# Order of the last output products and the engines of the final layer norm in a decoder layer on eight cores

## What was changed

The low and the high part of the hidden features now have four buffers in place of two. TensorE makes the down products of tiles 0 to 9 as before, but those of tiles 10 to 13 only after the gate and up products of tile 13: tiles 10 to 12 for batches 0 and 1, tile 13 for batches 0 and 1, then all four tiles for batch 2 and all four for batch 3. VectorE adds the residual of batches 1 and 3, GpSimd that of batches 0 and 2. The normalisation is done in the order 1, 0, 3, 2: VectorE makes a shift of minus mean times the reciprocal deviation, and ScalarE applies it with the scale in one activation.

```diff
--- before.py
+++ after.py
@@ -1605,6 +1605,9 @@
         TILES = FFN // P
         PIECES = 3
         STAGES = 4
+        HOLD = 4
+        ADDED_BY_POOL = (0, 2)
+        NORMED = (1, 0, 3, 2)
 
 
         WEIGHTS = []
@@ -1624,14 +1627,15 @@
         ds = sb("ds", [SEQ, HID], F32)
         act_g = sb("act_g", [P, 2, TOK], F32)
         hid = sb("hid", [P, 2, TOK], F32)
-        hid_h = sb("hid_h", [P, 2, TOK], F32R)
-        hid_l = sb("hid_l", [P, 2, TOK], F32R)
+        hid_h = sb("hid_h", [P, HOLD, TOK], F32R)
+        hid_l = sb("hid_l", [P, HOLD, TOK], F32R)
         stats = sb("stats", [SEQ, BATCH, 6], F32)
         mv = sb("mv", [SEQ, BATCH, 2], F32)
         ve = sb("ve", [SEQ, BATCH], F32)
         rstd = sb("rstd", [SEQ, BATCH], F32)
         minus_half = sb("minus_half", [SEQ, 1], F32)
         eps = sb("eps", [SEQ, 1], F32)
+        shift = sb("shift", [SEQ, BATCH], F32)
 
         ps_g = ctx.enter_context(nc.psum_tensor("f_ps_g", [P, 2, 512], F32))
         ps_u = ctx.enter_context(nc.psum_tensor("f_ps_u", [P, 2, 512], F32))
@@ -1652,11 +1656,12 @@
         down_done = sem("down_done")
         y_full = sem("y_full")
         y_scaled = sem("y_scaled")
-        y_added = sem("y_added")
+        y_added = [sem(f"y_added{i}") for i in range(2)]
         stats_done = sem("stats_done")
         mv_done = sem("mv_done")
         ve_done = sem("ve_done")
         const_done = sem("const_done")
+        shift_done = sem("shift_done")
         rstd_done = sem("rstd_done")
         out_done = sem("out_done")
         out_sent = sem("out_sent")
@@ -1709,8 +1714,8 @@
             with sp.Else():
                 for n in range(STAGES, len(WEIGHTS)):
                     load_weights(n)
-            for b in range(BATCH):
-                sp.wait_ge(out_done, b + 1)
+            for n, b in enumerate(NORMED):
+                sp.wait_ge(out_done, n + 1)
                 sp.dma_start(y_out[b], y[:, b, :]).then_inc(out_sent, 16)
             sp.wait_ge(out_sent, 16 * BATCH)
 
@@ -1739,26 +1744,52 @@
                     features(ps_g[:, tile % 2, 0:TOK], tile, 0).then_inc(g_full, 1)
                     features(ps_u[:, tile % 2, 0:TOK], tile, 1).then_inc(u_full, 1)
 
+                def output(tile, b):
+                    w_high, w_low = high(KINDS[2], tile), lows[:, tile % 2, 2, :]
+                    tokens = slice(b * SEQ, (b + 1) * SEQ)
+                    first, last = tile == 0, tile == TILES - 1
+                    nc.tensor.matmul(ps_y[0:SEQ, b, :], hid_h[:, tile % HOLD, tokens], w_high, start=first, stop=False)
+                    if low:
+                        nc.tensor.matmul(ps_y[0:SEQ, b, :], hid_h[:, tile % HOLD, tokens], w_low, start=False, stop=False)
+                    done = nc.tensor.matmul(ps_y[0:SEQ, b, :], hid_l[:, tile % HOLD, tokens], w_high, start=False, stop=last)
+                    if last:
+                        done.then_inc(y_full, 1)
+                    return done
+
                 def outputs(tile):
-                    w_high, w_low = weights(tile, 2)
+                    weights(tile, 2)
                     pe.wait_ge(hid_split, tile + 1)
                     for b in range(BATCH):
-                        tokens = slice(b * SEQ, (b + 1) * SEQ)
-                        first, last = tile == 0, tile == TILES - 1
-                        nc.tensor.matmul(ps_y[0:SEQ, b, :], hid_h[:, tile % 2, tokens], w_high, start=first, stop=False)
-                        if low:
-                            nc.tensor.matmul(ps_y[0:SEQ, b, :], hid_h[:, tile % 2, tokens], w_low, start=False, stop=False)
-                        done = nc.tensor.matmul(ps_y[0:SEQ, b, :], hid_l[:, tile % 2, tokens], w_high, start=False, stop=last)
-                        if last:
-                            done.then_inc(y_full, 1)
-                    if not last:
+                        done = output(tile, b)
+                    if tile < TILES - 1:
                         done.then_inc(down_done, 1)
 
-                for tile in range(TILES + 1):
-                    if tile < TILES:
-                        hidden(tile)
-                    if tile > 0:
+                if low:
+                    for tile in range(TILES + 1):
+                        if tile < TILES:
+                            hidden(tile)
+                        if tile > 0:
+                            outputs(tile - 1)
+                    return
+
+                held = range(TILES - HOLD, TILES)
+                for tile in range(TILES):
+                    hidden(tile)
+                    if 0 <= tile - 1 < TILES - HOLD:
                         outputs(tile - 1)
+                for tile in held[:-1]:
+                    weights(tile, 2)
+                    pe.wait_ge(hid_split, tile + 1)
+                for b in range(2):
+                    for tile in held[:-1]:
+                        output(tile, b)
+                weights(TILES - 1, 2)
+                pe.wait_ge(hid_split, TILES)
+                for b in range(2):
+                    output(TILES - 1, b)
+                for b in range(2, BATCH):
+                    for tile in held:
+                        output(tile, b)
 
             with pe.If(some_low(pe)):
                 tiles(True)
@@ -1779,6 +1810,9 @@
                 nc.scalar.activation(act_g[:, tile % 2, :], ps_g[:, tile % 2, 0:TOK], ACT.Silu, scale=gs[:, tile:tile + 1]).then_inc(g_act, 1)
                 for n in made_ready_after(tile):
                     make_ready(n)
+            for n, b in enumerate(NORMED):
+                act.wait_ge(shift_done, n + 1)
+                nc.scalar.activation(y[:, b, :], y[:, b, :], ACT.Identity, bias=shift[:, b:b + 1], scale=rstd[:, b:b + 1]).then_inc(out_done, 1)
 
         @block.vector
         def _(dve):
@@ -1801,21 +1835,35 @@
                     nc.vector.scalar_tensor_tensor(hid[:, i, :], ps_u[:, i, 0:TOK], us[:, tile:tile + 1], act_g[:, i, :],
                                                    ALU.mult, ALU.mult).then_inc(hid_done, 1)
                     dve.wait_ge(hid_done, tile + 1)
-                    if tile >= 2:
-                        dve.wait_ge(down_done, tile - 1)
-                    nc.vector.tensor_copy(hid_h[:, i, :], hid[:, i, :]).then_inc(hid_high, 1)
+                    if tile >= HOLD:
+                        dve.wait_ge(down_done, tile - HOLD + 1)
+                    j = tile % HOLD
+                    nc.vector.tensor_copy(hid_h[:, j, :], hid[:, i, :]).then_inc(hid_high, 1)
                     dve.wait_ge(hid_high, tile + 1)
-                    nc.vector.tensor_tensor(hid_l[:, i, :], hid[:, i, :], hid_h[:, i, :].bitcast(F32), ALU.subtract).then_inc(hid_split, 1)
+                    nc.vector.tensor_tensor(hid_l[:, j, :], hid[:, i, :], hid_h[:, j, :].bitcast(F32), ALU.subtract).then_inc(hid_split, 1)
+
+            def scale(b):
+                dve.wait_ge(y_full, b + 1)
+                nc.vector.tensor_tensor(y[:, b, :], ps_y[0:SEQ, b, :], ds[:, :], ALU.mult).then_inc(y_scaled, 1)
+
+            def add(b):
+                dve.wait_ge(y_scaled, b + 1)
+                nc.vector.tensor_tensor(y[:, b, :], y[:, b, :], x2[:, b, :], ALU.add).then_inc(y_added[1], 1)
 
             def statistics(b):
-                dve.wait_ge(y_added, b + 1)
+                if b in ADDED_BY_POOL:
+                    dve.wait_ge(y_added[0], ADDED_BY_POOL.index(b) + 1)
+                else:
+                    dve.wait_ge(y_added[1], b // 2 + 1)
+                n = NORMED.index(b)
                 nc.vector.bn_stats(stats[:, b, :], y[:, b, :]).then_inc(stats_done, 1)
-                dve.wait_ge(stats_done, b + 1)
+                dve.wait_ge(stats_done, n + 1)
                 nc.vector.bn_aggr(mv[:, b, :], stats[:, b, :]).then_inc(mv_done, 1)
 
-            def norm(b):
-                dve.wait_ge(rstd_done, b + 1)
-                nc.vector.tensor_scalar(y[:, b, :], y[:, b, :], mv[:, b, 0:1], rstd[:, b:b + 1], ALU.subtract, ALU.mult).then_inc(out_done, 1)
+            def shifted(b):
+                n = NORMED.index(b)
+                dve.wait_ge(rstd_done, n + 1)
+                nc.vector.tensor_scalar(shift[:, b:b + 1], mv[:, b, 0:1], rstd[:, b:b + 1], -1.0, ALU.mult, ALU.mult).then_inc(shift_done, 1)
 
             dve.wait_ge(scale_in, 32)
             with dve.If(some_low(dve)):
@@ -1823,29 +1871,44 @@
             with dve.Else():
                 tiles(False)
             dve.wait_ge(ds_in, 16)
-            for b in range(BATCH + 2):
-                if b < BATCH:
-                    dve.wait_ge(y_full, b + 1)
-                    nc.vector.tensor_tensor(y[:, b, :], ps_y[0:SEQ, b, :], ds[:, :], ALU.mult).then_inc(y_scaled, 1)
-                if 0 <= b - 1 < BATCH:
-                    statistics(b - 1)
-                if b >= 2:
-                    norm(b - 2)
+            scale(0)
+            scale(1)
+            add(1)
+            statistics(1)
+            statistics(0)
+            shifted(1)
```

(35 more changed lines are left out.)

## The program it belongs to

```python
def _layernorm(x, axis=-1, eps=1e-05):
    m = jnp.mean(x, axis=axis, keepdims=True)
    v = jnp.var(x, axis=axis, keepdims=True)
    return (x - m) / jnp.sqrt(v + eps)

gate = _dequant_linear(x, gate_wq, gate_scale)      # 512 -> 1792
up = _dequant_linear(x, up_wq, up_scale)
h = jax.nn.silu(gate) * up
ffn = _dequant_linear(h, down_wq, down_scale)       # 1792 -> 512
x = _layernorm(x + ffn, axis=-1)
```

## Baseline

| what | value |
|---|---|
| time, median of 3 runs | 598.25 us (594.66 to 599.97) |
| the profiled execution's own time | 603.81 us |
| its span, slowest core (core 1) | 602.0 us |
| spans of the eight cores | 584.1 to 602.0 us |
| granted TensorE clock of the slowest core | 0.944 |
| PE, DVE, ACT, POOL busy | 87%, 56%, 48%, 25% |
| first down product of tile 12, of tile 13 | 585.32 us, 587.31 us |

### One profiled run, no edit

The page is one execution under the profiler, slowest core; times in us unless marked ns, Lnnn a source line. Parts: engine busy times, 40 slices in busy tenths (PEclk is TensorE's granted clock), DMA queues, the critical chain, the costliest instruction groups (busy, mean ns, idle before and its releaser), DMA issues. The chain is left out here.

```text
span 602.0 us, 8693 instructions; the slowest of 8 cores (584.1 to 602.0 us)
## 1 busy us (share of the span) xinstructions
PE 522.3 (87%) x3161; PEld 357.3 (59%) x3161; DVE 334.2 (56%) x594; ACT 286.6 (48%) x463; POOL 149.9 (25%) x180
## 2 busy tenths in 40 slices
PE   2779898699898867999999999999999697499991
PEld 2777666577666635555565555555565343488880
DVE  2434355443376673887787777887885002233335
ACT  3310554534343120467776777667776582132220
POOL 1230676876556427010001000100000000000005
PEclk9789999999898997999999999999999797699997
DMA  8680364474752617937275464817211200241201
GB/s 188 146 264 4 100 203 135 142 147 124 138 174 80 107 47 125 124 88 143 56 108 103 85 106 85 138 43 140 66 54 37 31 1 1 88 140 52 54 0 54
DMA packets 35080, 59.01 MB, mean 98 GB/s; under 512 B 9929, under 2 KB 20874, under 8 KB 35034
## 3 DMA queue, kind: packets, MB, share of 16 engines
q1 hardware_dynamic: 29418, 48.18, 36.1%
q10 hardware_dynamic: 5616, 10.23, 7.1%
HBM read 49.10 MB, written 9.19 MB: 97 GB/s over the span
## 5 line engine op out<-in xcount | busy, mean ns | idle before, releaser
L1409 ACT ACTIVATE c_prob<-c_ps_st 120x800 f32<-120x800 f32 (+1 forms) x192 | 156.6, 838 | 86.7 <-PE c_ps_st L1319 79.5
L1439 DVE TENSOR_REDUCE c_pmax<-c_ps_mx 128x1 f32<-128x480 f32 (+1 forms) x252 | 150.6, 650 | 33.2 <-PE c_ps_mx L120 32.7
L1333 PE MATMUL c_ps_pv<-c_prob,vaug 120*17 120x400 f32 (+1 forms) x768 | 83.8, 509 | 0.4 <-ACT c_prob L1409 0.4
L967 POOL TENSOR_TENSOR e_cx_l<-e_cx_f,e_cx_h 128x480 fp32r<-128x480 f32 (+1 forms) x48 | 60.7, 1275 | 45.6 <-ACT e_cx_h L738 44.5
L1319 PE MATMUL c_ps_st<-c_qst,kst 128*120 128x400 f32 (+1 forms) x144 | 41.7, 384 | 5.3 <-DMA c_qst<-c_mrest_l 5.2
L1319 PEld LDWEIGHTS c_ps_st<-c_qst,kst 128*120 128x120 f32 (+1 forms) x144 | 23.6, 189 | 31.6 <-issue 13.9
L1319 PE MATMUL c_ps_st<-qst,kst 128*120 128x400 f32 (+1 forms) x144 | 40.4, 362 | 0.0
L1562 POOL CAST gate_h<-c_stage 128x512 fp32r<-128x512 int32 x12 | 7.4, 613 | 124.4 <-DMA c_stage<-gate 124.4
L120 PE MATMUL c_ps_mx<-kst,c_qst 96*128 96x480 f32 (+3 forms) x108 | 37.5, 399 | 0.1
L1801 DVE SCALAR_TENSOR_TENSOR f_hid<-f_ps_u,f_us,f_act_g 128x400 f32<-128x400 f32 x14 | 8.9, 634 | 48.7 <-PE f_ps_u L1731 48.7
L1319 PEld LDWEIGHTS c_ps_st<-qst,kst 128*120 128x120 f32 (+1 forms) x144 | 24.2, 182 | 18.0 <-issue 15.3
(11 more groups left out here) (223 smaller groups left out, 1091.0 us busy)
## 6 DMA issues: line engine op xcount, KB each, us to landing
e_cx_f<-ctxT SPq DMA_DIRECT2D x32, 240.0 KB, 3.5
kst<-kparts_scratch SPq DMA_DIRECT2D x36, 180.5 KB, 6.1
e_cx_f<-ctxT SPq DMA_DIRECT2D x16, 242.0 KB, 3.2
f_stage<-down SPq DMA_DIRECT2D x14, 256.0 KB, 2.6
c_stage<-gate ACTq DMA_DIRECT2D x13, 256.0 KB, 3.6
c_stage<-up ACTq DMA_DIRECT2D x13, 256.0 KB, 2.7
c_stage<-down ACTq DMA_DIRECT2D x13, 256.0 KB, 2.8
e_stage<-wqkv SPq DMA_DIRECT2D x6, 512.0 KB, 8.7
```

What stands on the lines that cost most here:

```text
L967: nc.gpsimd.tensor_tensor(cx_l[:, n % CX, 0:w], cx_f[:, n % CF, 0:w], cx_h[:, n % CX, 0:w].bitcast(F32), ALU.subtract).then_inc(cx_split, 1)
L1333: done = nc.tensor.matmul(ps_pv[32 * c:32 * c + VW, 0:REP * SEQ], vaug[0:KTN[k], b, k, GROUPS * part + c, :], prob[0:KTN[k], s % 2, c, :], ...
L1409: nc.scalar.activation(prob[0:KTN[k], s % 2, 2 * pair:2 * pair + 2, :], ps_st[0:KTN[k], pair, :, 0:REP * SEQ], ACT.Exp).then_inc(exp_done[ ...
L1439: nc.vector.reduce_max(out, scores, AX.X).then_inc(mx_read, 1)
```

## Expected

TensorE sets the pace until the last product, then a serial VectorE and GpSimd chain sets the end. That chain was to end near 597.0, about 1.4 us sooner than 598.45, with the store unchanged: forecast 596.8 us, range 593.5 to 600.0.

## On the chip

The kernel needs nearly the same time, 0.46% less.

| | before | after |
|---|---|---|
| time, median of 20 runs each | 598.04 us | 595.84 us |
| ratio, after to before | | 0.9954, 95% interval 0.9938 to 0.9971 |
| profiled execution's own time | 603.81 us | 594.6 us |
| span of its slowest core | 602.0 us (core 1) | 592.8 us (core 4) |

The ratio leaves out runs in which some cores had a lower clock and took longer, and the medians do not, so it is not their quotient. It is worth 2.7 us of 598 (1.7 to 3.7). The two profiled spans differ by 9.2 us, which is mostly spread: within the execution before, the cores' spans lay between 584.1 and 602.0 us. So the spans say little about a change of this size. Stretches within the last stage, read on all eight cores, say more.

What follows compares the result with a forecast made beforehand.

Steps and rivals of the forecast that it cites:

- the products cost the same wherever they stand: Down products on TensorE: 0.24 us for one product, so 32 held products take 7.6 us wherever they stand.
- the batches get a head start: Behind the reordered products: batch 0 full 4.3 us before batch 3, where it was 1.4; VectorE scales it from about 585.1.
- the time at which batch 3 is scaled: VectorE in the final norm: scaling of batch 3 queues behind the shift of batch 0, to about 592.
- the way to the shifts: Final norm: VectorE's add until 587.5, statistics of 1 and 0 end near 589.3, their shifts near 590.2 and 591.1.
- from there to the end: After batch 3's scaling: add 0.8, statistics 1.7, two deviations about 1.0 each, shift 0.2, ScalarE 0.7, ending near 597.0.
- The last two deviations: GpSimd near the end: about 1.0 us each, behind the first's aggregate.
- the 600 us that the prediction held against its own forecast: Counter-case in the final norm: adds of 1.3 and both shifts 1 us later, ScalarE ends at 600, time about 600 us.
- The store: From the last normalisation to the end of the span: stays at 3.5 us.

## Review

### Why the prediction was right in direction and range, and too small in size

The forecast was 596.8 us, 1.4 us sooner than before, within 593.5 to 600.0; measured were 595.84 us and a ratio of 0.9954 (0.9938 to 0.9971), 2.7 us sooner. The range holds the time before as well (598.04 us), so lying inside it says little of the mechanism. The tail says more, that is, the stretch from the start of the last down product to the end of the last normalisation: it was forecast at 8.15 us and measured 7.35.

**The main cause: counted from the last down product, the first batch is full 2.77 us sooner, with no product added.** The tail took 9.47 us before and takes 7.35 after, as means of the eight cores of one execution each. The first scaling on VectorE moved from 0.89 to 3.66 us ahead of the last down product. With the new order of the products alone, and the final norm exactly as it was, the tail is 6.76 us and the kernel took 595.36 us (ratio 0.9944, 0.9911 to 0.9976). With the old order and the final norm spread as in the change (two additions on VectorE, the batches in the order 1, 0, 3, 2, the normalisation on ScalarE) it is 10.09 us and 598.89 us (1.0036, 1.0004 to 1.0068). So the reordering gives 2.7 us of tail, and the spreading takes back about 0.6, in either order of the products (9.47 to 10.09, and 6.76 to 7.35). That 0.6 us is read from the traces alone: the ratios of the whole change (0.9954) and of the order alone (0.9944) lie inside each other's intervals.

**Right: the products cost the same wherever they stand, and the batches get a head start.** Forecast was batch 0 full 4.3 us before batch 3 where it was 1.4; in the kernel after batch 0's last product starts at 578.09 and batch 3's at 582.25, 4.16 us apart, since the 31 steps from the first held product (575.10) to the last (582.25) took 0.23 us each. The split of tile 13's hidden part was never waited for: on core 4 it was ready by 576.95, and tile 13's first down product, behind twelve others, started at 577.86:

```profile
575.10 0.39 PE L1751 MATMUL f_ps_y<-f_down_h,f_hid_h 128*100 128x512 f32 x1
...
576.37 0.58 DVE L1843 TENSOR_TENSOR f_hid_l<-f_hid,f_hid_h 128x400 fp32r<-128x400 f32 x1
...
577.86 0.39 PE L1751 MATMUL f_ps_y<-f_down_h,f_hid_h 128*100 128x512 f32 x1
```

**Mis-sized: the time at which batch 3 is scaled.** The forecast has the last product near 588.85 and the scaling of batch 3, queued behind the shifts of batches 1 and 0, done at about 592, that is 3.15 us after it. It was done 2.51 us after it (584.08 + 0.68 - 582.25, core 4 of the kernel after, as are the times below). The term that was too large is the way to the shifts. The first shift was put 2.7 us behind the end of VectorE's addition (587.5 to 590.2) and came 1.88 us behind it (581.27 to 583.15): the first aggregate of mean and variance starts 0.76 us behind the addition, and from there to the shift it took 1.12 us, where 1.33 had been read between aggregate and normalisation before. The forecast let the statistics of both batches, 1.8 us, pass ahead of the first deviation, though it needs only those of the first. GpSimd's small addition in between took 0.19 us here and 0.40 there. The second shift came 0.79 us behind the first and not 0.9. The other way, VectorE's addition was forecast to end 1.35 us before the last product and ended 0.98 before it. Together the second shift stood at 2.25 us and came at 1.69 (583.94 - 582.25).

**Nearly right, by terms that offset each other: from there to the end.** Forecast 5.0 us, measured 4.82 (584.76 to 589.58). VectorE's addition ended 1.10 us behind the scaling where 0.8 was put; it took 1.07 us, and GpSimd's ended at 585.31, inside it. The last two deviations (epsilon added and the power, on GpSimd) took 1.61 us together (586.88 to 588.49) and not about 2.0. The terms as listed give 5.4 us one after the other, and 4.6 if the deviations start behind the first of the two statistics, so the 5.0 stands between and is not their sum. The misses of 0.64 and 0.18 us point the same way and make up the 0.8 us by which the forecast tail was too long.

**Did not come: the 600 us that the prediction held against its own forecast.** That needed additions of 1.3 us and both shifts 1 us later. VectorE's additions took 1.36 and 1.07 us, but the second shift came 0.56 us sooner than forecast.

**Not foreseen: that the second half of the change works against the first.** The prediction took the two as one. The trace of the kernel before already had the ground for it: behind the first scaling GpSimd worked nearly throughout, with one wait of 0.23 us. Core 1, the scaling of batch 3, its addition, and that wait:

```profile
593.63 0.68 DVE L1829 TENSOR_TENSOR y_sb<-f_ps_y,f_ds 100x512 f32<-100x512 f32 x1
...
594.39 1.26 POOL L1843 TENSOR_TENSOR y_sb<-y_sb,x 100x512 f32<-100x512 f32 x1
...
596.83 0.40 POOL L1846 TENSOR_TENSOR f_ve<-f_mv,f_eps 100x1 f32<-100x1 f32 x1 [0.23 <-DVE f_mv L1814]
```

The spread took two additions from GpSimd (1.26 us each) and gave them to VectorE, which paid 1.36 and 1.07 us for them and became the engine that hardly waits, 0.6 us in all; GpSimd then stood still for 3.1 us. And with the batches in the order 1, 0, 3, 2, both of the last two batches' statistics stand behind the last addition: from its end to the end of all it takes 3.72 us (585.86 to 589.58), where it took 2.80 before (595.65 to 598.45). That is 0.92 more, against additions that are through 0.29 us sooner (7.27 us after the first scaling against 7.56). The difference of 0.63 is what the stretch from the first scaling to the end lost (10.36 to 10.99). How it divides between the split additions and the turned order was not tried. The normalisation on ScalarE relieves VectorE by two passes, but its finish, shift and then activation, takes 1.1 us behind the last power where one pass of VectorE took 0.59. With the split additions the two together bring 0.24 us (a tail of 7.59 with the normalisation back on VectorE, 7.35 with it on ScalarE).

**The store** was forecast to stay, and did: from the last normalisation to the end of the span, 3.29 us before and 3.30 after, mean of the eight cores. What the ratio shows beyond the 2.12 us of tail lies inside its interval of 1.7 to 3.7 us. The stretch from the first feed-forward product to the start of the last down product is a mean 68.98 us before and 68.46 after. It is 68.62 with the new order alone and 68.58 with the old order and the spread norm, so the half microsecond isn't the order's, and the order and its four buffers cost nothing there. The wait ahead of the stage's first product is longer by as much, 6.46 us after against 5.98 before, and it was 6.56 us with the old order and the spread norm.

### What to carry to other kernels

Where a long accumulation over tiles ends in a serial pass per batch, hold back the last few tiles' products and finish batch by batch: no product is added (here it took two more buffers for each hidden part), and the chain behind them starts while TensorE is still multiplying. Before spreading such a chain over more engines, ask which engine in it has no gap, and whether the one that takes the work has any; here GpSimd was relieved onto VectorE, which then hardly had any. And test the two halves of a change apart: the cores of one execution agreed within 0.03 us on the stretch from the last product to the last normalisation, though the total of this kernel varies by several microseconds.

### What the hardware showed that was not expected

**VectorE's addition of two SBUF tiles gets hardly anything done while GpSimd adds.** In the three kernels with split additions, all six of VectorE's ended 0.54 to 0.56 us after GpSimd's did, on every core, whether 0.8 us of them lay inside GpSimd's (the first of each kernel, 1.33 to 1.37 us long) or 0.5 (the second, 1.03 to 1.07). In the kernel after: 579.91 + 1.36 = 581.27 against 579.43 + 1.29 = 580.72. Such an addition beside an idle GpSimd is in none of these kernels; it would take about 0.69 us, an estimate between VectorE's subtractions of two SBUF tiles of 400 columns (0.58 us) and of 1024 (1.22 us, core 4 of the kernel after):

```profile
7.74 1.22 DVE L801 TENSOR_TENSOR e_w_l<-e_stage,e_w_h 128x1024 fp32r<-128x1024 f32 x1 [1.64 <-ACT e_w_h L711]
```

By that estimate some 0.15 us of it were done inside. GpSimd's own additions took 1.26 to 1.30 us beside VectorE's (1.50 where a normalisation pass stood in their way too), and 1.26 alone. The Trainium skill says in "SBUF — State Buffer", section "Who interferes with whom", that a VectorE instruction with two SBUF inputs contends with a GpSimd instruction that reads SBUF, and that the ports they share are an exclusive lock. By that rule the addition waits for the other to end, and these rows agree. A pair of additions split this way was done 1.84 us after GpSimd's start, where two in a row on GpSimd took 2.49, but it held VectorE for up to 1.37 us.

**A normalisation pass of VectorE is held up in the same way.** In the kernel before, the pass at 592.46 took 1.25 us and ended 0.28 us after GpSimd's addition (592.17 + 1.26 = 593.43). The next one, at 595.05, took 0.89 us and ended 0.29 us after GpSimd's addition (594.39 + 1.26 = 595.65). With no addition of GpSimd beside it such a pass took 0.52 to 0.55 us.

**VectorE's normalisation pass slows GpSimd's smallest work too.** With the order of the products alone, the addition of epsilon on a 100x1 column took 0.19 us for batch 0, and 0.37, 0.37 and 0.40 us for the others, each of which began inside a normalisation pass of VectorE (the last at 589.71 in one from 589.55 to 590.07). Where ScalarE normalises it took 0.19 to 0.20 throughout. With the additions split and the normalisation on VectorE, the power took 0.75 us in place of 0.55 where a normalisation pass began 0.2 us ahead of it, and the addition that began inside such a pass took 1.50 us in place of 1.26.

**ScalarE took up the normalisation with no table load.** Its four activations behind Silu took 0.81 us each and nothing stood ahead of them but the wait for the shift; the trace shows a table load of 1.28 us ahead of the stage's first Silu and none behind it. The Trainium skill, "ScalarE: Activation LUTs", section "Table sets: the hidden batching unit", says that identity is in every table set; the trace agrees.
